# Gated units: the projection of all local rows first, then of the attended rows

### What is the reference?

```python
gated = linear * jax.nn.gelu(pre_gelu, approximate=False)
local = gated[..., :EXPAND_DIM - DIM]
v = gated[..., EXPAND_DIM - DIM:]
...
scores = jax.nn.softmax(logits, axis=-1)
attn = jnp.einsum('bqk,bkd->bqd', scores, v)
return x + jnp.concatenate([local, attn], axis=-1) @ project
```

### What was edited?

The projection no longer goes tile by tile. It waits for `localT` alone and issues the local products of all six tiles, then waits for `attT` and issues the attended products. The start flag stands on the first product of each PSUM bank (tiles 0 and 4) and the stop flag on the last product of each bank.

```diff
         def project(n):
             o = take("project", n, 0, "y_h2", n + 1)
-            pe.wait_ge(S["y_attT"], n + 1)
             pe.wait_ge(S["x_localT"], n * 2 + 2)
             for t in range(NT):
-                for a, src in enumerate((localT, attT)):
-                    last = pe.matmul(o[:, t * P:(t + 1) * P], src[:, t * P:(t + 1) * P], project_sb[:, a, :],
-                                     start=(a == 0), stop=(a == 1))
+                pe.matmul(o[:, t * P:(t + 1) * P], localT[:, t * P:(t + 1) * P], project_sb[:, 0, :], start=(t % 4 == 0), stop=False)
+            pe.wait_ge(S["y_attT"], n + 1)
+            for t in range(NT):
+                last = pe.matmul(o[:, t * P:(t + 1) * P], attT[:, t * P:(t + 1) * P], project_sb[:, 1, :],
+                                 start=False, stop=(t % 4 == 3 or t == NT - 1))
             last.then_inc(S["y_proj"], 1)
```

### What did one profiled run look like?

How to read it: one execution, slowest core, us unless ns; L and a number is a source line. 1 busy time by engine, 2 the same in 40 slices (tenths; PEclk the granted TensorE clock), 3 DMA queues, 4 the chain that set the end, 5 groups by cost and what they waited for, 6 DMA issues and landing times. The chain is left out here.

```text
span 834.8 us, 15533 instructions
## 1 busy us (share of the span) xinstructions
PE 794.7 (95%) x5651; PEld 484.6 (58%) x5651; DVE 673.1 (81%) x1619; ACT 519.8 (62%) x1127; POOL 259.4 (31%) x253
## 2 busy tenths in 40 slices
PE   9799999999999999999999999879999999999996
PEld 5354554554554554454554444457778778787775
DVE  4898889889889889889889887577777887777854
ACT  4177776776776776776777777553564645646432
POOL 3562331331331341340341303222224333242222
PEclk9799999999999999999999999989999999999999
DMA  5360050050050051061041001000000000000001
GB/s 120 63 118 16 6 117 14 2 114 20 3 107 27 2 106 29 2 102 33 1 82 35 1 1 52 0 1 1 1 20 1 20 19 1 20 1 20 20 1 37
DMA packets 32427, 27.92 MB, mean 33 GB/s; under 512 B 5248, under 2 KB 31072, under 8 KB 32352
## 3 DMA queue, kind: packets, MB, share of 16 engines
q1 hardware_dynamic: 32112, 26.64, 15.5%
q10 hardware_dynamic: 240, 0.30, 0.2%
HBM read 4.76 MB, written 3.06 MB: 9 GB/s over the span
## 5 line engine op out<-in xcount | busy, mean ns | idle before, releaser
L429 ACT ACTIVATE probs<-ps_a 128x384 f32<-128x384 f32 (+1 forms) x732 | 299.7, 487 | 76.1 <-PE ps_a L625 71.1
L521 DVE TENSOR_REDUCE neg_max<-ps_a 128x1 f32<-128x512 f32 (+1 forms) x384 | 256.3, 683 | 55.3 <-PE ps_a L641 54.0
L625 PE MATMUL ps_a<-q_rep,k_rep 98*128 98x384 bf16 (+3 forms) x768 | 228.1, 323 | 1.3 <-DVE neg_max L523 1.2
L641 PE MATMUL ps_a<-k_rep,q_rep 96*128 96x512 bf16 (+3 forms) x768 | 218.5, 327 | 6.8 <-DVE neg_max L521 3.5
L656 PE MATMUL ps_pv<-probs,v_hat 128*32 128x364 f32 (+3 forms) x1536 | 140.6, 483 | 0.0
L641 PEld LDWEIGHTS ps_a<-k_rep,q_rep 96*128 96x128 bf16 (+1 forms) x768 | 76.3, 103 | 109.4 <-DVE neg_max L521 36.0
L523 DVE TENSOR_REDUCE neg_max<-ps_a 128x2 f32<-128x472 f32 x192 | 123.0, 641 | 0.0
L625 PEld LDWEIGHTS ps_a<-q_rep,k_rep 98*128 98x128 bf16 (+1 forms) x768 | 79.0, 104 | 58.1 <-ACT probs L429 30.3
L656 PEld LDWEIGHTS ps_pv<-probs,v_hat 128*32 128x32 f32 (+1 forms) x1536 | 40.1, 109 | 64.3 <-issue 58.5
L972 POOL TENSOR_SCALAR rs_v<-mv 128x6 f32<-128x6 f32 x8 | 2.0, 254 | 185.1 <-DVE mv L958 185.1
L258 POOL TENSOR_SCALAR qk_e<-qk_e 128x748 f32<-128x748 f32 x14 | 38.0, 2716 | 29.8 <-ACT qk_e L333 29.8
(11 more groups left out here) (222 smaller groups left out, 1225.6 us busy)
## 6 DMA issues: line engine op xcount, KB each, us to landing
q_rep<-parts_q SPq DMA_DIRECT2D x96, 96.0 KB, 3.7
k_rep<-parts_k SPq DMA_DIRECT2D x93, 96.0 KB, 3.6
xT<-in_x SPq DMA_DIRECT2D x8, 375.0 KB, 4.2
out_h<-y_out SPq DMA_DIRECT2D x7, 320.0 KB
q_rep<-max_T SPq DMA_DIRECT2D x32, 6.0 KB
w_sb<-in_w_T SPq DMA_DIRECT2D x2, 256.0 KB, 3.0
out_h<-y_out SPq DMA_DIRECT2D x8, 54.0 KB
k_rep<-parts_k ACTq DMA_DIRECT2D x3, 96.0 KB, 4.2
```

Source lines behind the costliest of these rows:

```text
L429: act.activation(probs[0:rows(kt), n % RING, 0:w], ps_a[0:rows(kt), 3 + n % 3, 0:w], ACT.Exp, scale=DH ** -0.5).then_inc(p_ready, 1)
L521: dve.tensor_reduce(neg_max[0:rows(t), 0, col:col + 1], ps_a[0:rows(t), c, :], AX.X, ALU.max, negate=True).then_inc(sc_max, 1)
L625: pe.matmul(out[0:rows(kt), 0:QW[qh]], k_rep[0:KM, cb % 2, h, kt * P:kt * P + rows(kt)], q_rep[0:KM, cb % 2, qh, h, 0:QW[qh]], start=True, ...
L641: last = pe.matmul(out, q_rep[0:KS, it % 2, t // QT, h, t % QT * P:t % QT * P + rows(t)], k_rep[0:KS, it % 2, h, 512:L] if c == 2 else k_r ...
```

### How fast was the old version?

| what | before |
|---|---|
| median of 3 runs (lowest to highest) | 838.88 us (836.3 to 841.2) |
| the profiled execution / its span | 836.78 us / 834.8 us |
| TensorE matmul busy | 794.7 us (95%) |
| VectorE busy | 673.1 us (81%) |
| ScalarE busy | 519.8 us (62%) |
| mean granted TensorE clock | 0.984 |

### What did the forecast say?

TensorE was taken to set the pace in the middle rounds, with VectorE's sum following. Filling the wait for the copy takes 8 x 1.03 = 8.2 us off 838.88, giving 830.7 us, range 828.2 to 834.2.

### Faster or slower?

The kernel now needs 1.3% less time.

The changed kernel takes 826.36 us (median of 4 runs, 823.97 to 829.52) beside 839.0 us for the kernel before, a ratio of 0.9872 (95% interval 0.9849 to 0.9895). The two medians are 12.6 us apart; the ratio, which is not the quotient of these two medians, stands for a win of 10.7 us (8.8 to 12.7). In 19 further runs the kernel before had a median of 837.3 us, 10.9 us above the changed kernel.

What follows compares the result with a forecast made beforehand.

Steps and rivals of the forecast that it cites:

- the moved work would fill the gap and nothing would give it back: Projection, middle rounds: 12 of 24 matmul instructions, about 1.37 us, run ahead of the wait; little is given back.
- The expected follow-up on VectorE: VectorE's sum behind the projection, idle for 1.37 us before it, can start at least 1.05 us sooner.
- The term that was mis-sized: TensorE's wait for the attended rows' copy: next round starts some 1.05 us sooner, taken as 1.03 in each of 8 rounds.
- a little for handing over: Allowance at the projection's wait, in the step from some 1.05 us a round to 1.03 us.
- The way to the other side: Projection: matmuls stretch the 0.80 us copy or wait on each other; 0.15 us net loss per round, about 840 us; slower: 0.03.

### Why was the prediction right in the mechanism and short in the size?

**The main cause.** Before the change TensorE stood still in each of eight rounds while ScalarE copied the transposed attended rows, and the local half of the projection, whose inputs had long been ready, stood still with it. The change runs that half in the gap, and each middle round went from 34.41 to 33.09 us. With both halves put back behind the wait, and the new order and flags kept, the kernel took 837.21 us against 837.3 for the kernel before (ratio 0.9998); with only the flags changed it took 837.2 us (ratio 1.000). The win (839.0 to 826.36 us, a ratio of 0.9872) thus comes from where the wait stands; the grouping and the opening of the accumulation once per bank gave nothing beyond the intervals of these two runs, which reach about 2 us to either side, and in both runs the middle rounds took 34.41 us as before. With half of the local products ahead of the wait, the time fell to 830.47 us and the middle rounds to 33.57, in between.

**That the moved work would fill the gap and nothing would give it back: right.** The twelve instructions take 12 x 0.112 = 1.34 us (weight loads from 762.78 to 764.12 us in the trace of the changed kernel), and the attended half follows without a break. The expected follow-up on VectorE came too: its sum still starts 0.2 us behind the next round's first matmul.

**The term that was mis-sized: 1.03 us a round; it measured 1.32.** The forecast took the gap from the matmul rows, which show 1.09 us of idle and gave it 1.05 us, and allowed a little for handing over. The 1.09 us run from the end of the last transpose in the record, which lies too late: six transposes last 0.82 us in the row, yet in the changed kernel the next matmul starts 0.65 us after the first of them (762.23 to 762.88). In the rows of the weight loads the recorded end lies closer to the next start: six loads last 0.69 us there, and the next starts 0.66 us after the first of them (762.12 to 762.78). They had nearly the true size, in the same trace of the kernel before (who waited on what; us in total, times, longest):

```profile
PEld banks L1718 <- issue: 10.4, 8, 1.3
```

8 x 1.30 = 10.4 us, where the matmul rows have 8.7. From that row the sum would have been 838.88 - 10.4 = 828.5 us. The rest of the distance to 826.36 us lies mostly in the starting value: the forecast subtracted from 838.88, the median of 3 runs, and in 19 further runs the kernel before had a median of 837.3 us. The Trainium skill, page "Perfetto Trace Analysis", section "Per-engine timelines", says that the profiler estimates a matmul's end and that its time is a model. This trace agrees, by the 0.17 us between 0.82 and 0.65. Within the gap, some 0.1 us was not the copy at all but a second, long fulfilled wait behind the first: with just the two waits swapped, a middle round of the kernel before took 34.30 us instead of 34.41.

**A term that was missing: the first round.** Between the two traces it gave 2.96 us, 1.6 more than a gap. Before the change the first projection ran at a granted clock of 0.62 (a mean of the two levels, 1.2 and 2.4 GHz) behind a stretch in which TensorE had worked little. These are the windows of the kernel before, ahead of the projection and over it (us, busy time and count of PE, PEld, DVE, ACT and POOL, granted clock, DMA share, GB/s):

```profile
563.00:564.80 1.80, 0.76 (x6) 0.52 (x6) 1.80 (x1) 0.80 (x1) 1.14 (x1) 1.00 0.02 5
564.80:569.30 4.50, 4.45 (x25) 4.48 (x26) 1.04 (x2) 0.00 (x0) 0.00 (x0) 0.62 0.02 4
```

TensorE was busy for 0.76 of 1.80 us, and then its clock fell. With the gap put back in the first round alone, the granted clock there was 0.63 and the round took 35.14 us, where the kernel before took 35.15. Of the five kernels with that gap in the first round, each profiled once, four show the slow clock, and neither of the two with the gap filled or half filled does. The fifth, with only the flags changed, kept a clock of 1.00 behind the same gap; what decides between the two stays open, and that the gap brings the slow clock is likely and not shown. The Trainium skill, page "TensorE: Matmul & The Clock Gate", section "Part 1: The HAM clock gate", has the clock at 1.2 GHz behind idleness and at 2.4 GHz under work. The trace agrees with these two levels: in the slow stretch of the kernel before, the pairs of matmul instructions start 0.43 us apart, and elsewhere 0.22.

```profile
565.22 0.64 PE L1718 MATMUL banks<-project_sb,attT 128*128 128x128 f32 x2
...
565.65 0.63 PE L1718 MATMUL banks<-project_sb,localT 128*128 128x128 f32 x2
```

Eight gaps of about 1.32 us and these 1.6 us make the 12.2 us that the two traces differ by from the first copy to the end. The measured times can't tell whether the first round's 1.6 us is a lasting part of the win: eight gaps alone are 10.6 us, and the ratio stands for 10.7, with an interval from 8.8 to 12.7.

**The way to the other side: did not happen.** The fear was that matmuls beside the copy would stretch it, or that a bank opened once would make matmuls wait. The copy took 0.80 us in the changed kernel too, with the local half's matmuls running beside it, and the products kept their distance of 0.112 us.

### What carries over to other kernels?

When several inputs of an accumulation are waited for together, order the products by when their inputs are ready and put each wait directly ahead of the first product that needs it; the products that need nothing fill the gap of the copy. When the gap before a matmul is to be priced, take the idle of the weight loads, or the distance from start to start, not the idle behind a modelled matmul end. In the middle round shown after the change, VectorE ends its last work before the sum at 765.72 us and starts the sum at 765.77, so in this place a further gain on TensorE alone would find almost no slack on VectorE; no run tried that.

With the products grouped by source, the accumulations of several row tiles are open in a PSUM bank at once, and the changed kernel sets the start flag once per bank. The Trainium skill, page "PSUM — Partial Sum Buffer", section "The four PSUM rules", says that two accumulations open at once in the same bank and the same quadrant of partitions must not both start with the clearing flag. No run here tries it otherwise.

### What was not expected of the hardware?

- A short gap may cost more than itself. Behind the gap of 1.2 to 1.3 us in the first round, four of five profiled executions ran the projection's 24 instructions partly at half the rate, 4.4 us instead of 2.8. In the later rounds, where TensorE had been at work for long, the same gap never did that in the profiled executions. Why the fifth execution kept its clock, and so whether the gap is the cause, stays open.
- A wait that is long fulfilled was not free where it stood behind one that was not: it cost 0.11 us a round. With half of the local products ahead the matmul behind the wait started 0.05 us after the copy's end; with the waits merely swapped, 0.15 us. The difference of 0.10 us is not explained.
